# Two-layer attention and mixture kernel: the first batch's queries, maxima and fold placed inside the first mixture, and the gathered sums one step later

### What does this kernel compute?

```python
def _L0_ffn_ref(x, router_w, router_b, w1, b1, w2, b2):      # E = 8 experts, K = 2, F = 256
    ...                                                       # top-2 routing, slots with a capacity of 1280
    h = gelu(einsum('ecd,edf->ecf', buf, w1) + b1[:, None, :])
    eo = einsum('ecf,efd->ecd', h, w2) + b2[:, None, :]
    eo_flat = concatenate([eo.reshape(E * cap, d), zeros((1, d))])
    out = zeros_like(xf).at[st].add(eo_flat[slot] * w)        # weighted sum of two gathered rows a token
    ...

def _L1_xattn_ref(x, cond, w_q, w_k, w_v, w_out, b_out):     # 16 heads of 64
    q = (x @ w_q).reshape(B, SQ, 16, 64)
    k = (cond @ w_k).reshape(B, SKV, 16, 64)
    v = (cond @ w_v).reshape(B, SKV, 16, 64)
    attn = softmax(einsum('bqhd,bkhd->bhqk', q, k) * 64 ** -0.5)
    out = einsum('bhqk,bkhd->bqhd', attn, v).reshape(B, SQ, 1024)
    return out @ w_out + b_out

x = x + _L0_xattn_ref(_layernorm(x), ctx, mask, ...)
x = x + _L0_ffn_ref(_layernorm(x), ...)
x = x + _L1_xattn_ref(_layernorm(x), ctx, ...)
x = x + _L1_ffn_ref(_layernorm(x), ...)
```

### Which lines change?

The first batch's queries (`fill("q0", 0)`, `fill("q1", 0)`), its coarse scores and maxima and the fold of the maxima are placed between tiles 45 and 66 of the first mixture, with the copies and the maxima on VectorE. The mixture's staged weights and transposed tiles lie in the memory of the attention's output (`o1s`) in place of that of the queries, and from tile 44 on the tiles' transposes use one PSUM bank in place of two. GpSimd gathers two batches less ahead, and VectorE's sum with gathered rows (`combine`), statistics and normalisation of a batch are done in the step `b + 3` that needs them, in other places of the step.

```diff
@@ -164,8 +164,8 @@
 
     if b >= LAST:
         return ({"oT0": 2, "oT1": 0, "y": 2} if n == LAST else {"oT0": 0, "oT1": 2, "y": 0})[name]
-    if n == 0 and name in ("q0", "q1"):
-        return {"q0": 2, "q1": 1}[name]
+    if n <= 1 and name in ("q0", "q1"):
+        return 2
     return {"q0": 0, "q1": 2, "oT0": 1, "oT1": 2, "y": 2}[name]
 
 
@@ -225,9 +225,15 @@
 
 
 SOON_TILES = {0: 2 * E0, 2: 4 * E0, 4: NT0}
-SUMS_AT = (30, 34, 49, 53)
+SUMS_AT = (30, 34, 49, 55)
 FIRST_NORMS = {38: 0, 43: 1}
 WEIGHTS_AT = 12
+
+
+TURN_AT = 44
+MOVE_AT, QUERY_AT, COARSE_AT, FOLD_AT = 45, (47, 54), (57, 63), 66
+TAKE_AT = {48: ("q0", 0), 53: ("q0", 1), 59: ("q1", 0), 60: ("q1", 1)}
+MAX_AT = {61: (0, 0), 62: (0, 1), 64: (1, 0), 65: (1, 1)}
 
 
 KVS = (2, 3, 4, 5, 6, 7, 0, 1)
@@ -411,7 +417,8 @@
         hT1 = [hT[r // 2][:, :, (r % 2) * P:(r % 2 + 1) * P] for r in range(DEEP)]
         ysb1 = [rows[:, XRING + r, 0:DM] for r in range(YRING)]
         W0 = F0 + 2
-        stage0, xsT0 = [s[:, 0:W0] for s in stage], [s[:, 3 * P:4 * P] for s in stage]
+        o1f = o1s[:, :, :].rearrange("p h d -> p (h d)")
+        stage0, xsT0 = [[o1f[:, 4 * P * r + c:4 * P * r + c + w] for r in range(DEEP)] for c, w in ((0, W0), (3 * P, P))]
         gu = sb("gu", [DM, E1, 2 * F1])
 
         xna0 = gu[:, 0:NB * DM // (2 * F1), :].rearrange("p e f -> p (e f)").rearrange("p (b d) -> p b d", b=NB)
@@ -440,6 +447,11 @@
         cf0, cf = sf[:, 0, 0:P // 2].bitcast(BF16), mf[:, 0, 0:P // 2].bitcast(BF16)
         S1, M1p, J1 = sf[:, 0:2, :], mf, [sf[:, 2, :], sf[:, 3, :], jf[:, :]]
         s_bank, st_bank, pj_bank = bank[0:2], bank[2:4], bank[4:6]
+
+        def first_bank(t):
+
+            return bank[5] if t % 2 and t < TURN_AT else bank[6]
+
         o_bank = [of[:, 0:QH * (D1 + 1)], mf[:, 0, 0:QH * (D1 + 1)]]
         g_bank, y_bank = bank[0:4], (of[:, 0:DM], jf[:, 0:DM])
 
@@ -901,28 +913,23 @@
                     root_before(2)
                     root_before(3)
                     store_tiles(NT0 - X0, NT0)
+                    low_halves(0, 0)
+                    low_halves(0, 1)
+                    bias(2)
                     fetch(4)
-                    fetch(5)
-                    low_halves(0, 0)
-                    fetch(6)
-                    bias(2)
-                    low_halves(0, 1)
-                    bias(3)
                     for b in range(1, NB):
-                        if inside(b + 3):
-                            root_before(b + 3)
                         if inside(b - 2):
                             root_after(b - 2)
                         if b % QH == 0 and 0 <= b // QH - 2:
                             score(b // QH - 2)
-                        if inside(b):
-                            low_halves(b, 0)
+                        low_halves(b, 0)
                         if inside(b + 3):
-                            bias(b + 3)
-                        if inside(b + 6):
-                            fetch(b + 6)
-                        if inside(b):
-                            low_halves(b, 1)
+                            root_before(b + 3)
+                        if inside(b + 2):
+                            bias(b + 2)
+                        if inside(b + 4):
+                            fetch(b + 4)
+                        low_halves(b, 1)
                     score(NQD - 2)
                     root_after(LAST - 1)
                     root_after(LAST)
@@ -1349,27 +1356,21 @@
 
                 def attention():
 
-                    pe.wait_ge(M0.y_evac, NT0 - 1)
-                    fill("q1", 0)
-                    coarse_half(0, 0)
+                    score_half(0, 1)
+                    coarse_half(1, 0)
+                    fill("q1", 1)
+                    weigh(0, 0)
+                    score_products(1, 0)
+                    coarse_half(1, 1)
+                    weigh(0, 1)
+                    turn(0)
                     pe.wait_ge(M0.y_evac, NT0)
-                    fill("q0", 1)
-                    coarse_half(0, 1)
-                    fill("q1", 1)
-                    score_products(0, 0)
-                    turn(-1)
-                    pe.wait_ge(selector_set, 6)
-                    score_shift(0, 0)
-                    coarse_half(1, 0)
-                    score_half(0, 1)
-                    coarse_half(1, 1)
-                    turn(0)
-                    weigh(0, 0)
                     fill("q0", 2)
-                    weigh(0, 1)
 
                     for b in range(1, LAST):
-                        score_half(b, 0)
+                        if b > 1:
+                            score_products(b, 0)
+                        score_shift(b, 0)
                         coarse_half(b + 1, 0)
                         weigh(b - 1, 2)
                         fill("q1", b + 1)
@@ -1484,8 +1485,8 @@
                         if t % 4 == 0:
                             pe.load(expert0[t // 4 % 3], tiles0[0:1, 0, t:t + 4])
                         pe.wait_ge(M0.xs_in[t % X0], 16 * (t // X0 + 1))
-                        need(pe, M0.xt_evac, t - 1)
-                        nc.tensor.transpose(pj_bank[t % 2][:, 0:P], xs[t % X0], ident[:, :]).then_inc(M0.xt_full, 1)
+                        need(pe, M0.xt_evac, t - 1 if t < TURN_AT else t)
+                        nc.tensor.transpose(first_bank(t)[:, 0:P], xs[t % X0], ident[:, :]).then_inc(M0.xt_full, 1)
                     if within(t - 2, NT0):
                         n = t - 2
                         pe.wait_ge(M0.staged, n + 1)
@@ -1539,9 +1540,21 @@
                 warm(LOAD_WARM)
                 for t in range(NT0 + 2):
                     body(t)
-                turn(-2)
+                    if t == MOVE_AT:
+                        turn(-2)
+                    for h in range(2):
+                        if t == QUERY_AT[h]:
+                            fill(f"q{h}", 0)
+                        if t == COARSE_AT[h]:
+                            coarse_half(0, h)
+                    if t == FOLD_AT:
+                        turn(-1)
                 body(NT0 + 2)
-                fill("q0", 0)
+                pe.wait_ge(M0.h_done, NT0)
+                score_products(0, 0)
+                pe.wait_ge(selector_set, 6)
+                score_shift(0, 0)
+                fill("q0", 1)
                 body(NT0 + 3)
                 attention()
                 drain()
@@ -1765,13 +1778,9 @@
 
                 def attention():
 
-                    take("q0", 0)
-                    take("q1", 0)
-                    take("q0", 1)
-                    turn(-1)
                     exponential(0, 0)
+                    exponential(0, 1)
                     take("q1", 1)
-                    exponential(0, 1)
                     turn(0)
                     take("q0", 2)
                     for b in range(1, LAST):
...
@@ -1859,7 +1868,10 @@
                 nc.scalar.activation(table[:, :], mhalf[:, 0:1], ACT.Gelu)
                 for t in range(NT0 + DRAIN0):
                     body(t)
-                turn(-2)
+                    if t == MOVE_AT + 1:
+                        turn(-2)
+                    if t == FOLD_AT + 1:
+                        turn(-1)
                 nc.scalar.activation(table[:, :], mhalf[:, 0:1], ACT.Exp)
                 attention()
                 drain()
@@ -2249,53 +2261,48 @@
 
                     normal_before(2)
                     normal_before(3)
-                    half_max(0, 0)
-                    half_max(0, 1)
                     half_max(1, 0)
-                    high_half(0, 0)
+                    high_half(0, 1)
+                    evacuate(0, 0)
                     half_max(1, 1)
-                    high_half(0, 1)
-                    combine(4)
-                    stats_before(4)
-                    aggregate_before(4)
-                    evacuate(0, 0)
-                    combine(5)
                     evacuate(0, 1)
-                    normal_before(4)
 
                     for b in range(1, LIGHT):
                         evacuate(b - 1, 2)
                         half_max(b + 1, 0)
                         evacuate(b - 1, 3)
-                        stats_before(b + 4)
-                        aggregate_before(b + 4)
+                        combine(b + 3)
+                        stats_before(b + 3)
+                        aggregate_before(b + 3)
                         evacuate(b, 0)
                         half_max(b + 1, 1)
                         high_half(b, 1)
                         evacuate(b, 1)
+                        normal_before(b + 3)
                         if inside(b - 2):
                             normal_after(b - 2)
-                        combine(b + 5)
                         add_output(b - 1)
                         stats_after(b - 1)
                         aggregate_after(b - 1)
                         if ranked_at(b - 1) is not None:
```

(43 more changed lines are left out.)

### What does the profiler show before the change?

One profiled execution on the slowest core, in us unless ns is written; L12 is line 12 of the kernel. 1 busy time (PEld: TensorE's weight loads), 2 busy tenths in 40 slices (PEclk: granted clock), 3 DMA queues, 4 the chain that ended last, 5 costly groups with the idle time before them and its releaser, 6 DMA issues.

```text
span 864.3 us, 31427 instructions
## 1 busy us (share of the span) xinstructions
PE 819.4 (95%) x11898; PEld 703.4 (81%) x11898; DVE 610.3 (71%) x1727; ACT 549.1 (64%) x1209; POOL 475.2 (55%) x580
## 2 busy tenths in 40 slices
PE   6999999888899988999999999999999999899997
PEld 3566666655599987998999999999999999897997
DVE  5788888757565658887777777777777767553664
ACT  2788888554577775666666657666576664224774
POOL 7132444376424447776647566575664534563666
PEclk7899999899999999999999999999999999999999
DMA  6444665716534433442573110110100000245441
GB/s 163 119 123 115 206 195 165 173 61 225 204 116 133 133 102 114 144 135 71 174 222 111 60 33 18 34 32 18 33 18 27 14 9 2 93 141 154 132 130 37
DMA packets 85860, 90.51 MB, mean 105 GB/s; under 512 B 15233, under 2 KB 70728, under 8 KB 84946
## 3 DMA queue, kind: packets, MB, share of 16 engines
q1 hardware_dynamic: 76658, 71.26, 27.7%
q0 software_dynamic: 8256, 17.01, 6.3%
q10 hardware_dynamic: 800, 0.24, 0.1%
HBM read 44.70 MB, written 42.01 MB: 100 GB/s over the span
## 4 chain that ended last, share of the span: by engine, by line
PE 79%; DVE 9%; issue 5%; POOL 2%; ACT 2%; DMA 1%; SPq 0%; DVEq 0%; POOLq 0%; ACTq 0%
PE of L1315 8%; PE sf L1269 8%; PE jf L1199 7%; PE sf L1240 4%; PE mf L1226 4%; PE jf L1208 4%; PE sf L1495 3%; PE sf L1504 3%; PE sf L1572 3%; PE sf L1208 3%; PE sf L1000 3%; PE sf L1406 3%; PE of L1046 2%; PE mf L1296 2%; PE jf L1203 2%
## 5 line engine op out<-in xcount | busy, mean ns | idle before, releaser
L857 POOL TENSOR_TENSOR pl<-pT,ph 128x512 bf16<-128x512 f32 x128 | 145.9, 1163 | 105.1 <-DVE ph L2141 100.0
L2147 DVE TENSOR_REDUCE cmxb<-mf 128x8 bf16<-128x1024 f32 x64 | 78.2, 1222 | 43.6 <-PE mf L1296 43.6
L783 POOL DMA_INDIRECT buf<-gu,slots x64 | 63.3, 990 | 66.0 <-PE of L1046 47.4
L1917 DVE TENSOR_REDUCE cmx<-mf 128x8 bf16<-128x1024 f32 x64 | 78.3, 1224 | 26.6 <-PE mf L1027 26.1
L1739 ACT ACTIVATE pT<-sf 128x1024 f32<-128x1024 f32 x64 | 66.7, 1042 | 28.6 <-PE sf L1279 28.6
L1269 PE MATMUL sf<-qTs,kTs 64*128 64x128 f32 x1024 | 74.4, 285 | 1.0 <-ACT pT L1739 1.0
L846 POOL DMA_INDIRECT gb<-eo,slots x64 | 64.9, 1015 | 18.4 <-issue 13.8
L1636 ACT ACTIVATE pTf<-sf 128x1024 f32<-128x1024 f32 x64 | 62.6, 1020 | 11.7 <-PE sf L1007 11.6
L1269 PEld LDWEIGHTS sf<-qTs,kTs 64*128 64x128 f32 x1024 | 62.2, 187 | 6.4 <-issue 1.3
L944 POOL DMA_INDIRECT out<-rows x47 | 46.2, 982 | 31.8 <-issue 18.7
L1199 PE MATMUL jf<-wo,oT 128*128 128x128 f32 x496 | 62.9, 280 | 0.0
(11 more groups left out here) (334 smaller groups left out, 2672.6 us busy)
## 6 DMA issues: line engine op xcount, KB each, us to landing
buf<-zero SPq DMA_DIRECT2D x12, 516.0 KB, 7.6
rows<-buf SPq DMA_DIRECT2D x47, 129.0 KB
buf<-zero SPq DMA_DIRECT2D x22, 256.0 KB, 3.8
eo<-zero SPq DMA_DIRECT2D x22, 256.0 KB
ctxT<-in_ctxP SPq DMA_DIRECT2D x24, 192.0 KB, 2.9
rows<-buf SPq DMA_DIRECT2D x71, 64.0 KB, 2.1
gu<-in_gu SPq DMA_DIRECT2D x4, 1024.0 KB, 7.5
kept<-kTs SPq DMA_DIRECT2D x6, 512.0 KB, 3.4
```

Of the source, the lines that this page charges most:

```text
L857: nc.gpsimd.tensor_tensor(pl[h][:, :, c, :], pT[h][:, :, c, :], ph[h][:, :, c, :], ALU.subtract)\
L1917: nc.vector.reduce_max(to, mf[:, :, :].rearrange("p c (j k) -> p c j k", j=QH), AX.X)\
L2147: nc.vector.reduce_max(cmx1[b % 2][:, :].rearrange("p (r k) -> p r k", r=2)[:, :, 4 * h:4 * h + 4], M1p[:, :, :].rearrange("p r (c k) -> p ...
```

### How long did it take before?

| | |
|---|---|
| time, median of 3 runs | 863.77 us (862.18 to 864.91) |
| profiled execution, its own time | 866.07 us |
| its span in the trace | 864.3 us |
| PE / PEld busy in the span | 819.4 us (95%) / 703.4 us (81%) |
| DVE / ACT / POOL busy | 610.3 (71%) / 549.1 (64%) / 475.2 (55%) us |
| chain of work that ended last | PE 79%, DVE 9%, issue 5%, POOL 2%, ACT 2%, DMA 1% |
| mean granted clock of TensorE | 0.978 of full speed |

### Did it help?

The kernel now needs 11.1% more time.

The changed kernel takes 958.8 us (median of 10 runs, 955.72 to 965.73) against 863.54 us for the kernel before (10 runs beside it), a ratio of 1.1115 with a 95% interval of 1.108 to 1.115. It is 11% slower, far outside the forecast range of 859 to 873 us.

The account below looks back on a forecast made before the run. The prediction took TensorE to bound the kernel where the change acts, with room only in the passage into the attention. Its terms, -2 + 4 + 1 = +3 us, gave 866.8 us; it predicted 866.5 us, range 859 to 873.

Parts of the forecast that it names:

- The forecast of no gain or a small loss: Whole kernel: +3 us, 866.8 us; chances 0.44 slower by over 0.3%, 0.22 within 0.3%, 0.34 faster.
- the sums: Late steps: sums with gathered rows, slowed beside GpSimd, delay an evacuation; 0.2 us average over 21 steps, 4 us.
- what a later normalisation costs: Batches 2 to 6: later normalisation delays the transposes ending a step, by 0.2 us or so, 1 us in all.
- The bound for a slow instruction: Steps: a sum with gathered rows takes 0.35 us, but up to 1.25 us beside GpSimd.
- a gather that had not landed: Passage into the attention: VectorE would no longer hold evacuations behind such a gather; part of the 2 us gain.
- The gain of the passage: Passage into the attention: 3 us idle left there and 1 in the mixture, against 5.8; gain about 2 us.

### Why was the prediction wrong?

**The main cause.** VectorE's normalisation of the coming batch (b+3) was put behind the cast that lets GpSimd's subtractions start, beside that of batch b-2. There the second of the two, in 21 late steps (from step 7 on) that of batch b+3 and in five early ones that of b-2, takes about 3.03 us instead of 0.34, on TensorE's path, once in nearly every step: it starts and then is held while GpSimd ends a gather and two subtractions. With the new order of the steps alone, in the kernel before, the time is 955.6 us; with the two normalisations moved back ahead of the cast in the changed kernel it is 869.4 us, against 958.8 us with the change as it was and about 864 us before.

**The forecast of no gain or a small loss had the right sign and a size 30 times too small.** It was +3 us; measured were +95. The right sign is owed to a cost that is real but small beside the loss, the sums; the cause of most of the loss was not in the forecast.

**The step that failed: what a later normalisation costs.** The forecast saw that the normalisation would come later in the step and gave it 0.2 us in batches 2 to 6, 1 us in all, and nothing in the late steps. In the kernel before it takes 0.34 us each time, and 0.2 us of delay leaves no room for a longer one. The forecast put the danger on the sums alone. Measured by the trace, TensorE waited 47.6 us for the normalisation of batch b+3 (22 times, mostly 2.3 us) and 12.5 us for that of batch b-2 (5 times). A duration belongs to a place in the schedule, not to an instruction: moved next to GpSimd's gather and subtractions the same instruction took nine times as long.

**The bound for a slow instruction was also read too low.** The forecast took 1.25 us for the worst case, the longest sum of the kernel before between 340 and 700 us. Over the whole trace of that kernel the longest is 3.03 us, and it stands in the very passage that the forecast looked at:

```profile
L2177 DVE SCALAR_TENSOR_TENSOR rows<-gb,wt,rows x64: 340/352/3031, 266.7 to 667.2; 128x128 f32<-128x128 f32 x64
```

```profile
327.83 3.49 DVE L2177 SCALAR_TENSOR_TENSOR rows<-gb,wt,rows 128x128 f32<-128x128 f32 x2
```

```profile
327.05 0.95 POOL L846 DMA_INDIRECT gb<-eo,slots  x1 [0.30 <-issue]
328.02 0.47 POOL L877 TENSOR_TENSOR rows<-rows,bo 128x128 f32<-128x128 f32 x1
328.43 2.27 POOL L857 TENSOR_TENSOR pl<-pT,ph 128x512 bf16<-128x512 f32 x2
```

The first of the two sums starts at 327.83, in the gather's last part, and its 3.03 us end at 330.86, 0.16 us after GpSimd's subtractions. The forecast spoke here of a gather that had not landed. But a wait for data shows as idle time ahead of an instruction, and this is busy time inside one, with no idle time ahead of it: the sum had started and could not go on. This row already shows the mechanism, at the size that the normalisation then paid.

**What holds it.** In the changed kernel a normalisation that comes 0.4 us into the gather ends 0.1 us after the second subtraction, 3.03 us later. With the gathers put behind the subtractions, and nothing else changed, it comes upon the first subtraction and ends with it, 1.18 us, and the kernel takes 896.9 us. The Trainium skill, "SBUF — State Buffer", section "Who interferes with whom", says of a VectorE instruction in a mode that uses two pairs of ports, which it says `tensor_scalar`, the form of this normalisation, can enter, that it contends with GpSimd for one of them: "Whoever issues first gets the shared pair for the whole instruction; the other **fully blocks** (not throttle)." The 1.18 us agree with it. The 3.03 us go further, as the wait spans the end of three GpSimd instructions in a row.

Not every normalisation that meets a gather with subtractions right behind it is held. In 15 late steps of the kernel before, that of batch b-2 starts 0.30 us ahead of the gather's end and takes 0.35 to 0.37 us. With both normalisations moved, it starts 0.30 to 0.42 us into the gather in 21 late steps and takes 0.34 or 0.35 us, and there the gather is the longer one, 1.22 to 1.33 us instead of 0.94 to 1.07. The held ones start 0.65 or 0.35 us ahead of the gather's end. Why these are not served between GpSimd's instructions and the others are stays open: the runs show where the hold arises in this schedule, and no rule that says where it would in another.

**The rest of the loss follows from the wait.** TensorE's own busy time rose from 819.4 to 844.7 us for the same 11898 matmuls, as its clock falls after it has stood still: the granted clock, 1.00 in every stretch from 240 to 850 us before, is 0.83 to 0.98 in those from 334 to 850 us after. Three stretches around one hold in the changed kernel (busy PE, PEld, DVE, ACT, POOL, then the granted clock):

```profile
357.00:360.60 3.60, 3.60 (x48) 3.58 (x45) 3.46 (x10) 2.05 (x4) 2.30 (x4) 1.00 0.91 301
360.60:363.70 3.10, 0.56 (x5) 0.20 (x3) 3.10 (x3) 0.27 (x1) 2.97 (x3) 0.90 0.18 46
363.70:367.50 3.80, 3.76 (x40) 3.47 (x41) 0.91 (x5) 1.05 (x4) 0.56 (x1) 0.50 0.02 4
```

TensorE is busy for 0.56 us of 3.1 and then has half its clock, 1.2 GHz instead of 2.4; the sixteen score matmuls there take 2.01 us where they take 1.09 at full clock. With both normalisations ahead of the cast the granted clock is 1.00 in all stretches from 240 to 750 us. The span grew by 92.4 us (956.7 less 864.3): TensorE's busy time by 25.3 us and its idle time by 67.1. Of the idle time, 60.1 us are waits for the two normalisations and 6.5 us more waits for evacuations (9.0 against 2.5). By place, 72.4 us of the loss lie in the late steps, from the first to the last matmul of the new values (385.8 us instead of 313.4), and 22.5 us between the mixture's first matmul and them (189.1 instead of 166.6).

**The cost that the forecast did name was real, and about twice its size.** It expected the sums, beside GpSimd's subtractions, to overrun the 1.2 us that an evacuation has to spare, by 0.2 us in 21 steps (there are 22), 4 us in all. In the kernel with both normalisations moved, TensorE waits 8.7 us in 23 times for it (2.5 us in 2 times in the kernel before), its late steps take 321.5 us instead of 313.4, 8.1 us more, and the kernel is 5 us (0.4 to 1.7%) slower than before. In most late steps of the changed kernel the pair of sums took 1.51 us, where two quick ones take 0.7. Simply putting them behind that evacuation isn't the cure: the kernel then took 22 us more, 16 of them in the late steps, as VectorE stood idle ahead of the evacuation and the sums, with the next maximum behind them, came later. No run took this cost away.

**The gain of the passage was forecast at 2 us, and the trace shows next to none.** From the mixture's first matmul to batch 2's first score matmul it is 104.5 us before (236.0 to 340.49) and 104.0 us after (232.1 to 336.05):

```profile
L1496 PE MATMUL sf<-o1s x284: 275/275/348, 232.1 to 312.4; 128*128 128x128 f32 x142
...
336.05 0.38 PE L1276 MATMUL sf<-qTs,kTs 64*128 64x128 f32 x2
```

In the passage (312 to 334.5 us) TensorE is indeed busier than it was, 19.5 us of 22.5 instead of 16.7. But the mixture pays for it: its first-weight matmuls spread over 80.3 us instead of 75.6, by 4.7 us, where about 2.7 us of work moved in. The other kernels with the moved work show the same, 79.6 to 80.5 us, and the one without it 76.1. With the later sums alone and nothing moved into the mixture the same distance is 102.6 us (235.5 to 338.13), so the little that was gained there came from the sums no longer standing in the passage, not from the moved queries. These differences of 1 to 2 us come from one trace each. The timed runs show no gain either: with the later sums alone the kernel takes 955.6 us, with the moved work as well 958.8 us.

### What carries over to other kernels?

Before an instruction of VectorE is moved, look at what GpSimd does at its new place, not at what the instruction took at the old one. Behind the instruction that sets GpSimd free is a place to suspect, and the trace has to be read there: the normalisation of batch b-2 took 0.36 us there in late steps of the kernel before and 3.03 us in early steps of the changed one. Here two lines moved ahead of it took 0.38 and 0.37 us on average and gave back 89 us. And when a row's busy time is long for its shape, look for the other engine that ends at the same moment, over the whole trace and not over one stretch of it.

### What did the runs show of the hardware that was not expected?

- In the changed kernel a VectorE instruction of 0.34 us that starts 0.3 to 0.4 us into a gather of GpSimd (0.65 us ahead of its end), with two subtractions queued behind, is held until the second subtraction ends, 3.02 to 3.05 us, 26 times. With one normalisation moved ahead of the cast, one that starts 0.65 to 0.71 us into the gather (0.35 us ahead of its end) is held for 2.73 to 2.75 us. Started on a subtraction, with the gathers behind, it is held to the end of that one only: 1.18 us.
- Others at nearly the same places are not held. Started 0.9 us ahead of the gather's end, a normalisation takes 0.33 to 0.35 us (27 times in the changed kernel, 21 with both moved); started 0.30 us ahead of it, 0.36 us (15 times in the kernel before). So 0.05 us in the start stand beside the difference between 0.36 and 2.74 us; whether they are its cause was not tested.
- Where GpSimd pauses after the gather, the hold is short: with one normalisation moved ahead of the cast, one at 403.29 us took 0.53 us and ended with the gather, which the next gather followed 0.3 us later.
- Ahead of one hold TensorE ran at 2.4 GHz; it did 0.56 us of work in 3.1 us, and the next 3.8 us ran at 1.2 GHz (granted 0.50). A wait of 2 to 3 us can thus cost more than itself.
